# A two-layer transformer with top-k talking-heads attention: two semaphores in turn on VectorE, the reciprocal of the sums on GpSimd, scale sums over every fourth column, and a loop of five batches

### Which function is being tuned?

```python
k = concatenate([mem_k, k]); v = concatenate([mem_v, v])    # 64 memory keys + 256 tokens
dots = einsum('bhid,bhjd->bhij', q, k) * DH ** -0.5
dots = einsum('bhij,hk->bkij', dots, pre_proj)              # mix heads
dots = where(causal, mask_value, dots)
kth  = top_k(dots, 64)[0][..., -1:]
attn = softmax(where(dots < kth, mask_value, dots))
attn = einsum('bhij,hk->bkij', attn, post_proj)
out  = einsum('bhij,bhjd->bhid', attn, v)                   # then Wout, bout
...
x = layernorm(x + attention(x))          # as above
x = layernorm(x + channel_mix(x))        # r * (relu(k)**2 @ W_v), token shift
x = layernorm(x + rope_attention(x))     # 16 heads of 8 channels
x = layernorm(x + top1_experts(x))       # 8 experts, 128 -> 512 -> 128
```

### What does the change do?

- The loop over batches 5 to 29 has a body of five batches in place of one (`UNROLL = 5`) and a hint on its back edge; the place in the ring of values is then known when the kernel is built, in place of being worked out from the loop's register.
- `spread_keys` on GpSimd moves from behind `normalise` to ahead of `below`.
- VectorE counts on two semaphores, one for even and one for odd steps. The `flush` at a step's end is gone; `settle`, between `count_above(n, 1)` and `maxima`, waits for the step before and brings its semaphore to zero.
- The reciprocal of the sums goes from VectorE (`reciprocal`) to GpSimd (a power of -1), and the sums have two buffers.
- `sum_sizes` reads every fourth column in place of every second; the table of the guess, built on the host, follows `SAMPLE`.

```diff
+UNROLL = 5
-SAMPLE = 2
+SAMPLE = 4
+        minus_one = sb("minus_one", P, 4)
-        psumA = sb("psumA", P, 4)
+        psumA = [sb(f"psumA{i}", P, 4) for i in range(2)]
-        dve_did = sem("dve_did")
+        dve_dids = [sem(f"dve_did{i}") for i in range(2)]
 def iterations(eng, iteration):
+            assert STEPS * UNROLL % RING == 0 and (nb - 7) % UNROLL == 0
             for it in range(-1, 5):
-                iteration(it, flags(it, nb))
-            with eng.Fori(5, nb - 2) as it:
-                iteration(it, set("LPAFBCMD"))
+                iteration(it, flags(it, nb), it % UNROLL)
+            with nc.Fori(1, (nb - 2) // UNROLL, engines=[eng.engine], hint_back_edge=True) as rounds:
+                for k in range(UNROLL):
+                    iteration(rounds * UNROLL + k, set("LPAFBCMD"), k)
...
 # GpSimd
-            def probs_kept():
+            def probs_kept(m):
                 pool.wait_ge(kept_ready, 1)
                 pool.sem_inc(kept_ready, -1)
                 pool.sem_inc(S_free, 1)
                 pool.sem_inc(E_free, 1)
+                pool.tensor_tensor(rsumA[m % 2][:, :], psumA[m % 2][:, :], minus_one[:, :], ALU.pow).then_inc(pool_did, seq.up())
+                pool.wait_ge(pool_did, seq.n)
+                pool.sem_inc(pool_did, -seq.reset())
...
                 if live(it, n, -1):
-                    probs_kept()
+                    probs_kept(n - 1)
+                if n == STEPS - 1 and "F" in on:
+                    spread_keys(0)
+                if n == 0 and "B" in on:
+                    spread_keys(P // 2)
                 if "A" in on:
                     below(n, 0)
...
                     normalise(n - 1)
-                if n == STEPS - 1 and "F" in on:
-                    spread_keys(0)
-                if n == 0 and "B" in on:
-                    spread_keys(P // 2)
...
 # ScalarE
-                    values_out(STEPS * (it + (n > 0)) + (n - 1) % STEPS)
+                    values_out(STEPS * (turn + (n > 0)) + (n - 1) % STEPS)
...
 # VectorE
-            seq = Count()
+            seqs = [Count(), Count()]
+            seq, dve_did = seqs[0], dve_dids[0]
...
             def keep(n):
-                                             accum_out=psumA[:, u:u + 1]).then_inc(dve_did, seq.up())
-                dve.wait_ge(dve_did, seq.n)
-                dve.reciprocal(rsumA[n % 2][:, :], psumA[:, :]).then_inc(kept_ready, 1)
+                                             accum_out=psumA[n % 2][:, u:u + 1]).then_inc(*((kept_ready, 1) if u == 3 else (dve_did, seq.up())))
...
+            def settle(i):
+                if seqs[i].n:
+                    dve.wait_ge(dve_dids[i], seqs[i].n)
+                    dve.sem_inc(dve_dids[i], -seqs[i].reset())
...
-            def step(it, n, on):
+            def step(it, n, on, turn):
+                nonlocal seq, dve_did
+                seq, dve_did = seqs[n % 2], dve_dids[n % 2]
...
                     count_above(n, 1)
+                settle((n + 1) % 2)
                 if live(it, n, 1):
                     maxima(n + 1)
...
                     keep(n)
-                flush()
...
             iterations(dve, iteration)
+            flush()
...
 # TensorE
-                    attend((n - 1) % STEPS, (STEPS * it + n - 1) % RING, last_of_batch=(n == 0))
+                    attend((n - 1) % STEPS, (STEPS * turn + n - 1) % RING, last_of_batch=(n == 0))
```

More of the change, by code:

```diff
@@ L437, in load_tiles, with iteration @@
                     sp.dma_start(wst[i][q][:, :], a["experts"][bass.ds(first_weight, P), :]).then_inc(wst_full[i], 16)
-            def iteration(it, on):
+            def iteration(it, on, turn):
                 if "L" in on:
@@ L457, in _ @@
             seq = Count()
-            for dst, value in ((ones[:, :], 1.0), (ident[:, :], 0.0), (minus_half[:, :], -0.5),
+            for dst, value in ((ones[:, :], 1.0), (ident[:, :], 0.0), (minus_half[:, :], -0.5), (minus_one[:, :], -1.0),
                                (x1T[:, 0:1], 0.0), (vals1[:, :, :, :], 1.0), (taken[:, :], TAKEN)):
@@ L684, in step, with iteration @@
                     rows_written()
-            def iteration(it, on):
+            def iteration(it, on, turn):
                 for n in range(STEPS):
-                    step(it, n, on)
+                    step(it, n, on, turn)
             iterations(pool, iteration)
@@ L1088, in flush @@
             def flush():
-                if seq.n:
-                    dve.wait_ge(dve_did, seq.n)
-                    dve.sem_inc(dve_did, -seq.reset())
+                for i in range(2):
+                    if seqs[i].n:
+                        dve.wait_ge(dve_dids[i], seqs[i].n)
+                        dve.sem_inc(dve_dids[i], -seqs[i].reset())
+            def settle(i):
+                if seqs[i].n:
+                    dve.wait_ge(dve_dids[i], seqs[i].n)
+                    dve.sem_inc(dve_dids[i], -seqs[i].reset())
             def statistics(src, i):
```

### Where does the old version spend its time?

One profiled execution on the slowest core, in us unless ns is written; L12 is line 12 of the kernel. 1 busy time (PEld: TensorE's weight loads), 2 busy tenths in 40 slices (PEclk: granted clock), 3 DMA queues, 4 the chain that ended last, 5 costly groups with the idle time before them and its releaser, 6 DMA issues. The chain is left out here.

```text
span 4374.0 us, 100200 instructions
## 1 busy us (share of the span) xinstructions
PE 3792.7 (87%) x23118; PEld 3280.7 (75%) x23118; DVE 3654.5 (84%) x13316; ACT 3092.9 (71%) x8940; POOL 2475.7 (57%) x5854
## 2 busy tenths in 40 slices
PE   7877888999988898898879988899899998897866
PEld 5456777887877777787768877787787887787755
DVE  2499899999988988998989999899999999998223
ACT  0477788878777777777767778778777777886221
POOL 0266566666666566656556666666666666665122
PEclk9888989888888988888878889889988888987555
DMA  1000000000000000000000000000000000000013
GB/s 37 4 4 4 4 6 18 17 19 17 18 16 19 17 18 6 18 17 17 18 16 18 18 7 17 18 17 18 17 19 18 18 18 6 17 16 16 27 48 89
DMA packets 53744, 80.38 MB, mean 18 GB/s; under 512 B 9308, under 2 KB 40418, under 8 KB 52996
## 3 DMA queue, kind: packets, MB, share of 16 engines
q1 hardware_dynamic: 48132, 64.79, 5.1%
q0 software_dynamic: 4864, 9.00, 0.6%
HBM read 64.78 MB, written 10.10 MB: 17 GB/s over the span
## 5 line engine op out<-in xcount | busy, mean ns | idle before, releaser
L481 POOL TENSOR_TENSOR work<-work,S 128x512 f32<-128x512 f32 x512 | 652.3, 1274 | 897.9 <-POOLq L520 680.5
L1458 PEld LDWEIGHTS pv_bank<-vals,E1T 128*128 128x128 f32 x4096 | 626.8, 241 | 14.5 <-issue 12.9
L1458 PE MATMUL pv_bank<-vals,E1T 128*128 128x9 f32 x4096 | 623.6, 290 | 1.0 <-PEq L1451 1.0
L967 DVE SCALAR_TENSOR_TENSOR work<-S,threshold,taken 128x192 f32<-128x192 f32 (+1 forms) x1024 | 495.4, 520 | 140.5 <-DVEq L965 140.1
L828 ACT ACTIVATE signs<-S,fit 128x192 f32<-128x192 f32 (+1 forms) x1024 | 506.6, 503 | 66.2 <-ACTq L824 65.4
L551 POOL TENSOR_SCALAR Pr<-Pr,rsumA 128x192 f32<-128x192 f32 (+1 forms) x1024 | 485.9, 492 | 89.5 <-POOLq L494 83.3
L1423 PE MATMUL acc_bank<-vals,PT 128*128 (+1 forms) x3072 | 526.1, 339 | 0.0
L818 ACT ACTIVATE E<-S,neg_top 128x192 f32<-128x192 f32 (+1 forms) x1024 | 435.7, 500 | 119.9 <-ACTq L815 119.9
L709 ACT ACTIVATE PT<-bank 128x512 f32<-128x512 f32 x512 | 297.9, 602 | 313.0 <-ACTq L783 308.2
L828 ACT ACTIVATE signs<-S,neg_t 128x192 f32<-128x192 f32 (+1 forms) x1024 | 513.1, 535 | 4.1 <-ACTq L824 4.1
L755 ACT ACTIVATE E<-bank,negmax 128x256 f32<-128x256 f32 x1024 | 399.0, 470 | 155.4 <-ACTq L752 155.0
(11 more groups left out here) (223 smaller groups left out, 8368.8 us busy)
## 6 DMA issues: line engine op xcount, KB each, us to landing
wst<-experts_dram SPq DMA_DIRECT2D x70, 578.0 KB, 4.1
vals<-experts_dram SPq DMA_DIRECT2D x10, 578.0 KB, 4.1
xs<-sorted_dram SPq DMA_DIRECT2D x70, 65.0 KB, 2.8
xload<-L_attn_x_dram SPq DMA_DIRECT2D x32, 128.0 KB, 2.1
xres<-L_attn_x_dram SPq DMA_DIRECT2D x32, 128.0 KB, 2.1
out_dram<-yout,ids_i POOLq DMA_INDIRECT x80, 2.4
sorted_dram<-xrow,slot_i POOLq DMA_INDIRECT x64
keys<-sorted_dram SPq DMA_DIRECT2D x10, 65.0 KB, 2.5
```

The source lines that it names most:

```text
L481: pool.tensor_tensor(work[:, h, :], work[:, h, :], S[n % AHEAD][:, h, :], ALU.add).then_inc(below_ready, 1)
L967: last = dve.scalar_tensor_tensor(out=work[:, h, c0:c1], in0=S[n % AHEAD][:, h, c0:c1], scalar=threshold[:, u:u + 1], in1=taken[:, 0:1].br ...
L1458: last = pe.matmul(pv[:, t, h, :], E1T[i][:, jt, t, :], vals1[:, jt, h, :], start=(jt == 0), stop=(jt == T - 1))
```

### How fast was the old version?

| | us |
|---|---|
| median of 3 runs (lowest to highest) | 4353.74 (4342.19 to 4354.9) |
| profiled execution: its own time / its span | 4376.54 / 4374.0 |
| PE busy (matmuls) | 3792.7 (87%) |
| DVE busy | 3654.5 (84%) |
| ACT busy | 3092.9 (71%) |
| POOL busy | 2475.7 (57%) |
| mean granted TensorE clock | 0.85 of full |

### What was predicted before the run?

VectorE was taken to bound the kernel where the change acts. Savings of 113, 69 and 58 us made 240 us, credited at 65% as 155 us; less 40 us for repairs, net 115 us: 4240 us, range 4150 to 4370 us.

### Faster or slower?

Change in run time: +3.8%.

The changed kernel takes 4520.53 us (median of 4 runs, 4515.35 to 4532.06) where the kernel before took 4354.32 us: a ratio of 1.0382, 95% interval 1.0363 to 1.0401. It is slower by 166 us. The profiled execution has a span of 4514.6 us against 4374.0 us, with VectorE busy for 3757.2 us (3654.5 before), GpSimd for 2842.1 us (2475.7 before), TensorE for 3799.7 us (3792.7 before) and a mean granted clock of 0.844 (0.85 before).

A forecast was written before the change was run, and what follows sets the result against it.

The forecast's parts named there:

- The reciprocal becomes a power on GpSimd, which is idle for 46 of 125 us: Each step's end: the reciprocal's 0.18 us leaves VectorE for idle GpSimd; with the flush's gap, 113 us saved.
- One or two more repairs, 40 us: Coarser scale: thresholds miss the window more often; one repair before, about 25 us; one or two more cost 40 us.
- the way to the slower side: Counter-case: half the samples worsen the first guess, about eight steps repaired, 200 us, time 4400 us; chance of slower 0.15.
- The sums save 134 ns in each of 512 reductions, 69 us: VectorE's absolute sums: 128 elements on average in place of 256, estimated 275 ns against 409 ns, 69 us less.
- The gaps at the step's end and at the back edges go, and 65% of it shows: VectorE: 0.44 us in 256 steps, 113 us; 20 of 25 back edges, 58 us; 65% of 240 us credited, 155 us.
- VectorE bounds these steps: In 125 us of the middle VectorE is busy 115.1 us, TensorE 112.7 us; inside steps VectorE runs back to back.

### Why was the prediction wrong?

The kernel was forecast at 4240 us, in a range of 4150 to 4370 us; it took 4520.53 us, 166 us slower than before. Two things cost this, and each was shown alone.

The main one is the power of -1 that GpSimd makes in place of VectorE's reciprocal. With the sums over every second column again, the kernel took 4449.65 us with the power and 4248.08 us with a multiplication of the same tiles in its place (which leaves out the reciprocal): its length costs 201 us. Against the reciprocal put back on VectorE, the power cost 111 us (4338.74 to 4449.65 us) with the finer sums and 86 us (4434.26 to 4520.53 us) with the coarser ones.

The other one is the coarser scale, sums over every fourth column. It costs 71 us with the power in place (4449.65 to 4520.53 us) and 96 us with the reciprocal on VectorE (4338.74 to 4434.26 us), by four more repairs. What the change wins elsewhere is 117 us (4364.72 us before in the same session, 4248.08 us with neither cost). These add up to 201 + 71 - 117 = 155 us by the way they are formed, the 4520.53 us less the 4364.72 us; the 166 us are against the 4354.32 us of the kernel before in the session of the changed kernel.

- **The reciprocal becomes a power on GpSimd, which is idle for 46 of 125 us: this step failed, and it is the main one.** The forecast set the idle time against the work and gave the power no price. The room was there, but not at that place. At the start of each step GpSimd makes the addition that VectorE's next maxima (`upper_eight`) wait for, and the power stands ahead of it in GpSimd's order. The addition does not pass it: in 194 of the 256 steps it is GpSimd's next operation, as a rule 0.27 us after the power's end. VectorE's waits ahead of those maxima went from 17.1 us to 144.2 us. The addition, being late, also came to lie beside VectorE's cuts (the instructions of `count_above`), 153 of which it lengthened by 79 us, where before it lengthened 45 by 41 us. The cuts' busy time grew from 495.4 to 593.4 us; about half of that is the early spreading of the keys, which lengthened 39 cuts by 51 us. With the multiplication in place of the power the waits fell from 141.3 to 70.0 us and the cuts from 583.0 to 504.8 us, 149 of the 201 us; where the other 52 us lie was not traced. The price of a power stood in the trace of before, in the layer norm's own power on GpSimd, which the forecast did not read:

```profile
L560 POOL TENSOR_TENSOR rstd<-var,minus_half 128x6 f32<-128x6 f32 x28 | 38.1, 1360 | 2.3
...
L560 POOL TENSOR_TENSOR rstd<-var,minus_half 128x2 f32<-128x2 f32 x44 | 32.0, 728 | 3.7
```

  Six columns took 1360 ns and two took 728 ns; from these I estimate about 1.04 us for four, and they took 1.28 us, seven times VectorE's 0.18 us for the reciprocal.

- **One or two more repairs, 40 us: mis-sized.** There were four more. VectorE's busy time in the repairs' maxima, replacements and loads went up by 99 us, about 25 us for each, so the forecast's unit price held and the count was wrong. The forecast named more repairs as the way to the slower side, with eight of them. Four were enough, and not only with the power's cost on top: with the reciprocal put back on VectorE and five repairs, the kernel took 4434.26 us, 70 us more than before the change.

- **The sums save 134 ns in each of 512 reductions, 69 us: mis-sized.** They saved 17.3 us of busy time. The forecast took the price of an element from contiguous reductions and from sums over every second column. The groups with the shapes apart, before and then after, show what an element costs:

```profile
L1040 DVE TENSOR_REDUCE sizes<-S 128x2 f32<-128x320 f32 x256 | 121.8, 476 | 0.0
L1040 DVE TENSOR_REDUCE sizes<-S 128x2 f32<-128x192 f32 x256 | 87.6, 342 | 39.1 <-DVEq L1035 39.1
```

```profile
L1048 DVE TENSOR_REDUCE sizes<-S 128x2 f32<-128x160 f32 x256 | 110.8, 433 | 0.0
L1048 DVE TENSOR_REDUCE sizes<-S 128x2 f32<-128x96 f32 x256 | 80.4, 314 | 39.1 <-DVEq L1043 39.1
```

  Over every second column 128 more elements cost 134 ns, 1.05 ns for each; over every fourth 64 more cost 119 ns, 1.86 ns for each. Half the elements at nearly twice the price save almost nothing. The Trainium skill, in SBUF — State Buffer, section Door 1: The DMA port swizzle, says that SBUF has lines of 16 bytes and that accesses go at full rate only with two or more in a line. By that rule four floats are one line, every fourth column has one access in each and every second has two; the two prices agree with it.

- **The gaps at the step's end and at the back edges go, and 65% of it shows: right in direction, and near in sum partly by luck.** Without the sums this was 171 us (113 for reciprocal and flush, 58 for the back edges); the forecast credited 65%, as TensorE has little slack, which is 111 us. With a short operation in place of the power, and one repair, the kernel was 117 us faster than before. The gap ahead of the first cut fell from 140.5 us to 5.0 us in the changed kernel; the forecast let five back edges stay, and after the first step no gap there is over 0.38 us. But the early keys, which the forecast gave no price, are in the 117 us too. In the kernel before, 29 of 80 compares in VectorE's `choose_tiles` ran beside the spreading of the keys on GpSimd and were lengthened; with the keys earlier only one was. The group before and after shows 45 us of VectorE's time:

```profile
L1152 DVE TENSOR_SCALAR taken_up<-backlog,longest 128x9 f32<-128x9 f32 x80 | 65.2, 815 | 2.8
```

```profile
L1165 DVE TENSOR_SCALAR taken_up<-backlog,longest 128x9 f32<-128x9 f32 x80 | 20.2, 252 | 2.8
```

  Against these 45 us stand the cuts that the early keys lengthened, by 51 us in the changed kernel. The 0.26 us of the step's end were put down to the flush, and most of it goes with the reciprocal: with it back on VectorE and no flush, 0.15 us stayed, and that kernel took 4338.74 us, 91 us more than with the short operation on GpSimd. Per step reciprocal and gaps around it came to 0.37 us there (0.04 + 0.18 + 0.15), 95 us in 256 steps.

That VectorE bounds these steps was right: four repairs less the shorter sums gave it 82 us more to do (99 less 17), with GpSimd's part unchanged, and the kernel took 71 to 96 us longer. Not tried were a division or another short way to a reciprocal on GpSimd, and the early keys alone: what moving the keys back would give is open.

### What carries over to other kernels?

An engine's idle share is no price for work that is moved to it: look for what stands next in its order at that place and who waits for that, and take the operation's duration from the same operation on that engine, which the trace often has already. A tuning size that decides how often a rare, expensive path runs has to be priced by count times the cost of that path, and the count should be taken from the data ahead of the run, which was not done here: five repairs in 256 steps instead of one cost 99 us of VectorE, and the shorter sums saved 17.3 us. Fewer elements at a wider stride can cost nearly the same time: compare per element at that stride.

### What did the runs show of the hardware?

A power on GpSimd over 128 x 4 elements took 1277 ns, a multiplication of the same tiles in the same place 454 ns.

A VectorE operation with two tensors in SBUF was held up while GpSimd's addition ran, and operations with one tensor beside the same additions were not. One step of the changed kernel (start, duration, engine, line) has both:

```profile
2050.63 0.66 DVE L1048 TENSOR_REDUCE sizes<-S 128x2 f32<-128x96 f32 x2
2050.66 1.28 POOL L485 TENSOR_TENSOR work<-work,S 128x512 f32<-128x512 f32 x1 [0.27 <-POOLq L524]
2051.21 0.94 DVE L975 SCALAR_TENSOR_TENSOR work<-S,threshold,taken 128x192 f32<-128x192 f32 x1
...
2053.34 1.27 POOL L485 TENSOR_TENSOR work<-work,S 128x512 f32<-128x512 f32 x1 [0.28 <-POOLq L484]
...
2053.75 0.73 DVE L985 MAX8 window<-work 128x8 f32<-128x192 f32 x2
```

The cut that took 0.41 us alone took 0.94 us and ended 0.21 us after the addition; all 153 such cuts of the trace ended 0.21 to 0.22 us after it. The Trainium skill, in SBUF — State Buffer, section Who interferes with whom, has the rule for it: a VectorE operation with two SBUF inputs and a GpSimd operation that reads SBUF exclude each other, and the second waits for the first to end. The trace agrees: the maxima and the reductions, with one tensor input, kept their lengths (the 192-wide maxima took 344 ns beside an addition and 343 ns otherwise).

One tensor input alone did not keep every operation free: the compare of `choose_tiles`, of one tensor of 128 x 9 with a column, took 815 ns on average in the kernel before, where 29 of 80 ran beside the spreading of the keys on GpSimd, and 252 ns in the changed kernel, where one did.
